# One block and one step list for every stage ahead of attention

### What is the reference?

```python
def reference(x, ...):                      # x: 4 x 128 x 32 x 32, float32; T = 1024 tokens per batch
    x = nonlocal(x)                         # th, ph, g = 1x1 convs to 64 channels; softmax(th'ph) g; conv back; + x
    t = tokens(x)                           # 4 x 1024 x 128
    t = t + attention(layernorm(t))
    t = t + ffn(layernorm(t))               # 8 experts, top 2, hidden 341
    return from_tokens(t)

def attention(x, ...):                      # 16 heads of 64 (32 nope + 32 rope), value width 32
    cq, ckv = rms(x @ Wcq), rms(x @ Wckv)   # latents of 48 and 32
    q  = [cq @ Wq_nope, rope(cq @ Wq_rope)]
    k1 = [ckv @ Wk_nope, rope(x @ Wk_rope / 16)];  v1 = ckv @ Wv
    idx = sort(top_k(x @ W_imp, 256));  sel = x[idx]
    ks = rope_half(sel @ Wsel_k);  vs = sel @ Wsel_v
    kw = rope_half(x @ Wwin_k);    vw = x @ Wwin_v
    g = softmax(mean(x @ Wgate))
    return (g0 * attn(q, k1, v1, causal) + g1 * attn(q, ks, vs) + g2 * attn(q, kw, vw, window 64)) @ Wproj
```

### What was edited?

The three blocks of each iteration and the loop over the batches are gone; there is one block with one list of steps for all four batches, written out. The list begins with the nonlocal layer and the norm of batch 0. Then come, for each batch b, two stretches: first the early steps of b merged with five window-key jobs and the eight window-value tiles of b; then the nonlocal layer and norm of b+1 merged with the other 15 jobs (three window-key, eight query, four selected-key) and two value tiles of b. `merged` deals the second list out between steps of the first in proportion to assumed costs. The normed input has two copies, one for each parity of the batch; the one-hot matrices of the gather lie in the copy that is free. Nonlocal work is confined to banks 0 to 3: the exact scores use two banks instead of four, and the maxima are turned once over all eight tiles instead of twice over four. The early steps keep their arithmetic, and wait on counts that grow with the batch.

```diff
     m.wsv = [sb(n, [C, NH * VD], F32R) for n in ("wsv_hi", "wsv_lo")]
 
     m.xnT = sb("xnT", [C, T])
-    m.xnh = sb("xnh", [C, T], F32R)
-    m.xnl = sb("xnl", [C, T], F32R)
+    m.xnh = sb("xnh", [C, 2, T], F32R)
+    m.xnl = sb("xnl", [C, 2, T], F32R)
     m.cqs = sb("cqs", [P, T], F32R)
     m.k1a = sb("k1a", [P, T], F32R)
     m.k1b = sb("k1b", [P, T], F32R)
...
-    m.scr = sb("scr", [P, 4, T], F32R)
+    m.scr = sb("scr", [P, 2, T], F32R)
...
-    m.mrows = [m.obuf[0:NT, 2 * T + CH + k * P:2 * T + CH + (k + 1) * P] for k in range(2)]
+    m.mrow = m.obuf[0:NT, 2 * T + CH:2 * T + CH + P]
...
-    with nc.Fori(0, B) as b:
-        nonlocal_block(nc, m, b)
-        normed(nc, m)
-        heads_block(nc, m, Kept(d, b), d["x_next"][b])
+    phase_block(nc, m, [Kept(d, b) for b in range(B)])
...
+def nonlocal_steps(b):
+    units = NC * NT
+    todo = [("proj", b, c) for c in range(NC)] + [("va", b)] + [("approx", b, t) for t in range(NT)] + [("turn", b)]
+    todo += [("score", b, 0), ("score", b, 1)]
+    for u in range(units):
+        todo += [("value", b, u)] + ([("score", b, u + 2)] if u + 2 < units else [])
+        if u % NT == NT - 1:
+            todo.append(("y", b, u // NT))
+    todo += [("wo", b, c) for c in range(NC)] + [("kept", b, "t2")] + ([("load", b + 1)] if b + 1 < B else [])
+    return todo + [("tokens", b, k) for k in range(2)] + [("stats", b)] + [("turnx", b, k) for k in range(2)] + \
+        [("pa", b, k) for k in range(2)]
+def early_steps(b):
+    names = ["squares", "spread", "latents", "low", "key"]
+    return [("early", b, name, 0) for name in names] + [("early", b, "count", t) for t in range(NT)] + \
+        [("kept", b, "k1")] + [("early", b, name, 0) for name in ("place", "gather", "chosen")]
+def head_steps(b, jobs, vals, last):
+    todo = []
+    for n, job in enumerate(jobs):
+        todo += fills(b, *job)
+        todo.append(("add", b) + job)
+        if last:
+            todo.append(("round", b) + last)
+        last = job
+        if vals:
+            todo.append(("vals", b) + vals.pop(0))
+    return todo + [("vals", b) + x for x in vals], last
+COST = {"proj": 3.0, "va": 2.0, "approx": 1.2, "turn": 2.0, "score": 0.5, "value": 0.9, "y": 1.0, "wo": 2.0, "tokens": 1.0,
+        "stats": 6.0, "turnx": 1.5, "pa": 1.5, "fill": 0.7, "vals": 0.7, "squares": 3.0, "spread": 1.0, "latents": 2.5,
+        "low": 2.0, "key": 12.0, "count": 2.6, "place": 5.0, "gather": 8.0, "chosen": 1.0}
+def cost(step):
+    return COST.get(step[2] if step[0] == "early" else step[0], 0.0)
+def merged(one, other):
+    total, whole = max(sum(map(cost, one)), 0.1), sum(map(cost, other))
+    todo, spent, given, at = [], 0.0, 0.0, 0
+    for step in one:
+        todo.append(step)
+        spent += cost(step)
+        while at < len(other) and given <= whole * spent / total:
+            todo.append(other[at])
+            given += cost(other[at])
+            at += 1
+    return todo + other[at:]
+def phase_steps():
+    keys = [("k", g, c) for g in range(NG) for c in range(NC)]
+    rest = [("q", g, c) for g in range(NG) for c in range(NC)] + [("s", g, 0) for g in range(NG)]
+    todo = nonlocal_steps(0)
+    for b in range(B):
+        one, last = head_steps(b, keys[:KEYS_EARLY], [("w", t) for t in range(NT)], None)
+        two, last = head_steps(b, keys[KEYS_EARLY:] + rest, [("s", t) for t in range(KEEP // P)], last)
+        two.append(("round", b) + last)
+        todo += merged(early_steps(b), one)
+        todo += merged(nonlocal_steps(b + 1), two) if b + 1 < B else two
+    return todo
+KEYS_EARLY = 5
+STEPS = phase_steps()
...
+    def onehot(self, b, t):
+        half, at = divmod(t, NT // 2)
+        return self.spare[b % 2][half][:, at * KEEP:(at + 1) * KEEP]
...
+def nonlocal_tensor(pe, m, s, step):
+    e, ps, b = m.views, m.ps, step[1]
+    kind = step[0]
+    if kind == "proj":
+        c = step[2]
+        if b > 0 and c == 0:
+            pe.wait_ge(s["x_loaded"], 16 * b)
+            pe.wait_ge(s["cq_lo"], 2 * b)
+            pe.wait_ge(s["sell_done"], b)
+        xc = e.x[:, c * CH:(c + 1) * CH]
+        pe.matmul(ps[:, c, :], m.wt2[:], xc, start=True, stop=True).then_inc(s["proj_ready"], 1)
+        pe.matmul(ps[:, 2 + c, :], m.wp2[:], xc, start=True, stop=True).then_inc(s["proj_ready"], 1)
+    elif kind == "va":
+        pe.wait_ge(s["lo_ready"], 4 * b + 1)
+        for t in range(NT):
+            mm = pe.matmul(ps[:, 0, t * CI:(t + 1) * CI], e.x[:, t * P:(t + 1) * P], m.wg[:], start=True, stop=True)
+        mm.then_inc(s["va_ready"], 1)
+    elif kind == "approx":
+        t = step[2]
+        if t == 0:
+            pe.wait_ge(s["hi_ready"], 4 * (b + 1))
+            pe.wait_ge(s["lo_ready"], 4 * (b + 1))
+            pe.wait_ge(s["va_done"], 2 * (b + 1))
+        if t >= 2:
+            pe.wait_ge(s["max_done"], NT * b + t - 1)
+        for c in range(NC):
+            mm = pe.matmul(ps[:, 2 * (t % 2) + c, :], e.th_a[:, t * P:(t + 1) * P], e.ph_a[:, c * CH:(c + 1) * CH],
+                           start=True, stop=True)
+        mm.then_inc(s["approx_ready"], 1)
+    elif kind == "turn":
+        pe.wait_ge(s["max_done"], NT * (b + 1))
+        pe.transpose(ps[0:NT, 0, 0:P], e.negm, m.ident[:]).then_inc(s["max_turned"], 1)
+    elif kind == "score":
+        u = step[2]
+        c, j = divmod(u, NT)
+        if u == 0:
+            pe.wait_ge(s["th_moved"], 16 * (b + 1))
+            pe.wait_ge(s["mrow_moved"], 16 * (b + 1))
+        if u >= 2:
+            pe.wait_ge(s["exp_done"], NC * NT * b + u - 1)
+        pe.matmul(ps[:, u % 2, :], e.ph_a[:, j * P:(j + 1) * P], e.th_a[:, c * CH:(c + 1) * CH], start=True, stop=False)
+        pe.matmul(ps[:, u % 2, :], e.ph_b[:, j * P:(j + 1) * P], e.th_b[:, c * CH:(c + 1) * CH], start=False, stop=True)\
+            .then_inc(s["s_ready"], 1)
+    elif kind == "value":
+        u = step[2]
+        c, j = divmod(u, NT)
+        pe.wait_ge(s["exp_done"], NC * NT * b + u + 1)
+        pe.matmul(ps[:, 2 + c, :], e.va[:, j, :], m.probf[:, (u % 4) * CH:(u % 4 + 1) * CH],
+                  start=(j == 0), stop=(j == NT - 1)).then_inc(s["pv_ready"], 1)
...
+def nonlocal_scalar(act, m, s, step):
+    e, ps, b = m.views, m.ps, step[1]
+    kind = step[0]
+    if kind == "proj":
+        c = step[2]
+        cc = slice(c * CH, (c + 1) * CH)
+        act.wait_ge(s["proj_ready"], 4 * b + 2 * c + 1)
+        act.activation(e.th_a[:, cc], ps[:, c, :], ACT.Identity, bias=m.bias[:, 0:1]).then_inc(s["hi_ready"], 1)
+        act.wait_ge(s["proj_ready"], 4 * b + 2 * c + 2)
+        act.activation(e.ph_a[:, cc], ps[:, 2 + c, :], ACT.Identity, bias=m.bias[:, 1:2]).then_inc(s["hi_ready"], 1)
+    elif kind == "score":
+        u = step[2]
+        n = NC * NT * b + u
+        act.wait_ge(s["s_ready"], n + 1)
+        if n >= 4:
+            act.wait_ge(s["pv_ready"], n - 3)
+        act.activation(m.probf[:, (u % 4) * CH:(u % 4 + 1) * CH], ps[:, u % 2, :], ACT.Exp).then_inc(s["exp_done"], 1)
...
+def nonlocal_vector(dve, m, s, step):
+    e, ps, b = m.views, m.ps, step[1]
+    kind = step[0]
+    if kind == "proj":
+        c = step[2]
+        cc = slice(c * CH, (c + 1) * CH)
+        if c == 0:
+            dve.memset(e.va[:, :, CI:2 * CI], 1.0).then_inc(s["va_done"], 1)
+            if b > 0:
+                dve.wait_ge(s["k1_kept"], 64 * b)
+        dve.wait_ge(s["hi_ready"], 4 * b + 2 * c + 1)
...
+                if step[0] == "load":
+                    sp.wait_ge(s["t2_done"], NC * b)
+                    sp.dma_start(m.x[:], d["x_next"][b - 1]).then_inc(s["x_loaded"], 16)
+                elif step[0] == "va":
+                    sp.wait_ge(s["hi_ready"], 4 * (b + 1))
+                    sp.dma_start(m.th_b[0:64, :].bitcast(F32), m.scr[0:64, 0, :].bitcast(F32)).then_inc(s["th_moved"], 16)
+                elif step[0] == "turn":
+                    sp.wait_ge(s["mrow_done"], b + 1)
+                    sp.dma_start(m.th_b[64:65, :].bitcast(F32), m.mrow).then_inc(s["mrow_moved"], 16)
+                elif step[0] == "kept" and step[2] == "t2":
+                    sp.wait_ge(s["t2_done"], NC * (b + 1))
+                    sp.dma_start(kept[b].t2, m.t2[:]).then_inc(s["t2_kept"], 16)
+                elif step[0] == "kept":
+                    sp.wait_ge(s["k1_copied"], 2 * (b + 1))
+                    sp.dma_start(kept[b].k1a, m.k1a[:].bitcast(F32)).then_inc(s["k1_kept"], 16)
+                    sp.dma_start(kept[b].k1b, m.k1b[0:HD].bitcast(F32)).then_inc(s["k1_kept"], 16)
+                    sp.wait_ge(s["v1_done"], b + 1)
+                    sp.dma_start(kept[b].v1, m.v1[:].rearrange("p t n -> p (t n)")).then_inc(s["k1_kept"], 16)
+                    sp.wait_ge(s["gates_done"], b + 1)
+                    sp.dma_start(kept[b].gates, m.gates[:]).then_inc(s["k1_kept"], 16)
+                elif step in HALVES_OF:
                     n = HALVES_OF.index(step)
                     if step[0] == "round":
...
```

(192 more changed lines are left out.)

317 lines of the change are left out of this document (107 added, 210 removed).

### What does the profiler show before the change?

How to read it: one execution, slowest core, us unless ns; L and a number is a source line. 1 busy time by engine, 2 the same in 40 slices (tenths; PEclk the granted TensorE clock), 3 DMA queues, 4 the chain that set the end, 5 groups by cost and what they waited for, 6 DMA issues and landing times. The chain is left out here.

```text
span 2936.4 us, 47406 instructions
## 1 busy us (share of the span) xinstructions
PE 2361.4 (80%) x16660; PEld 1563.1 (53%) x16660; DVE 1690.2 (58%) x3159; ACT 1219.0 (42%) x2665; POOL 536.5 (18%) x575
## 2 busy tenths in 40 slices
PE   5666766665499999799999799999899999630896
PEld 3444535443365666465666465666465665320785
DVE  4754847466455664555665555665555665450676
ACT  2323423233054554354554355455355455410442
POOL 0230504215000110100110100110100110136332
PEclk9777877877699999899999899999899999855997
DMA  2361715427846556446556446556546643241113
GB/s 91 139 243 36 288 58 211 170 89 293 183 102 131 122 125 128 106 102 136 122 119 126 106 104 137 127 109 126 115 104 131 132 104 73 91 84 48 48 51 109
DMA packets 222999, 361.11 MB, mean 123 GB/s; under 512 B 68810, under 2 KB 124717, under 8 KB 222384
## 3 DMA queue, kind: packets, MB, share of 16 engines
q1 hardware_dynamic: 218448, 349.72, 47.7%
q0 software_dynamic: 4320, 8.43, 0.9%
HBM read 230.10 MB, written 126.56 MB: 121 GB/s over the span
## 5 line engine op out<-in xcount | busy, mean ns | idle before, releaser
L1342 ACT ACTIVATE prob<-ps 128x512 f32<-128x512 f32 (+5 forms) x1600 | 637.5, 441 | 740.8 <-PE ps L1293 587.5
L1395 DVE TENSOR_REDUCE maxima<-ps 128x1 f32<-128x512 f32 (+3 forms) x768 | 387.1, 547 | 299.2 <-PE ps L1224 151.2
L1314 PE MATMUL ps<-prob,plain 128*32 128x512 f32 (+5 forms) x3200 | 512.1, 443 | 0.0
L1400 DVE TENSOR_REDUCE maxima<-ps 128x2 f32<-128x512 f32 (+1 forms) x512 | 294.5, 607 | 245.0 <-PE ps L1232 98.6
L1365 POOL TENSOR_TENSOR products<-products,sums 128x256 f32<-128x256 f32 x192 | 140.7, 733 | 1611.3 <-DVE sums L1386 1610.1
L1386 DVE RECIPROCAL sums<-sums 128x256 f32<-128x256 f32 x192 | 331.5, 1736 | 104.2 <-ACT sums L1353 104.2
L1285 PE MATMUL ps<-q1a_s,k1a_s 128*128 128x512 f32 (+3 forms) x768 | 303.1, 395 | 0.0
L1293 PE MATMUL ps<-q1b_s,k1b_s 128*128 128x512 f32 (+3 forms) x768 | 301.1, 393 | 0.0
L1314 PE MATMUL ps<-prob,v_s 128*32 128x512 f32 (+3 forms) x1536 | 284.3, 491 | 0.0
L1221 PE MATMUL ps<-k1a_s,q1a_s 128*128 128x512 f32 (+3 forms) x768 | 233.3, 372 | 8.7 <-DMA k1a_s<-k1ah_dram 8.3
L1285 PEld LDWEIGHTS ps<-q1a_s,k1a_s 128*128 128x128 f32 x768 | 147.1, 192 | 126.8 <-issue 118.1
(11 more groups left out here) (329 smaller groups left out, 4774.3 us busy)
## 6 DMA issues: line engine op xcount, KB each, us to landing
qh_dram<-pairs SPq DMA_DIRECT2D x96, 512.0 KB, 3.7
kwh_dram<-pairs SPq DMA_DIRECT2D x64, 512.0 KB, 2.7
qa_s<-qh_dram SPq DMA_DIRECT2D x128, 256.0 KB, 4.5
kwa_s<-kwh_dram SPq DMA_DIRECT2D x128, 256.0 KB, 7.6
q1a_s<-qh_dram SPq DMA_DIRECT2D x128, 256.0 KB, 4.7
qb_s<-qh_dram SPq DMA_DIRECT2D x64, 256.0 KB, 9.2
kwb_s<-kwh_dram SPq DMA_DIRECT2D x64, 256.0 KB, 10.0
k1a_s<-k1ah_dram SPq DMA_DIRECT2D x32, 512.0 KB, 6.8
```

The costliest lines, as they stand in the source:

```text
L1314: mm = pe.matmul(ps[at:at + VD, SCORES + k % 2, q0 - c * CH:q0 - c * CH + w], w_, m.prob[:, n % PROBS, h, 0:w], start=first, stop=True, sk ...
L1342: act.activation(m.prob[:, u % PROBS, h, 0:w], ps[:, turn % SCORES, 0:w], ACT.Exp, scale=SCALE).then_inc(s["exp_done"], 1)
L1395: ins = dve.tensor_reduce(partial[:, h, i, part:part + 1], bank[:, 0:w], AX, ALU.max)
L1400: ins = dve.tensor_reduce(negs[1 if kind == "max1" else 2][:, at:at + 2], bank.rearrange("p (i n) -> p i n", i=2)[:, :, 0:w], AX, ALU.max, ...
```

### How long did it take before?

| what | value |
|---|---|
| time, median of 3 runs | 2943.45 us (2938.68 to 2945.27) |
| profiled execution's own time | 2938.53 us |
| its span | 2936.4 us |
| busy over the span: PE, DVE, ACT, POOL | 80%, 58%, 42%, 18% |
| span from the first nonlocal matmul to the end of the last heads block | about 28 to 735 us |

### Did it help?

The kernel now needs 2.8% less time.

| | before | after |
|---|---|---|
| median time | 2942.52 us (4 runs) | 2860.12 us (4 runs, 2858.26 to 2862.42) |
| ratio, 95% interval | | 0.9721 (0.9704 to 0.9738) |
| span of the profiled execution | 2936.4 us | 2858.6 us |
| distance of two batches ahead of attention | about 176 us | about 150.5 us |

The account below looks back on a forecast made before the run. It took the part ahead of attention to be bound by stage order, not by an engine; its stretches summed to 631 us where 735 stood, 104 us less, with attention and experts unchanged: likeliest 2838 us, range 2795 to 2875.

Parts of the forecast that it names:

- That no engine limits the part, only the order of its stages: Ahead of attention: no engine is the bound but stage order; iterations 176 us apart, PE busy 116 and DVE 108 per batch.
- The first stretch: Early steps with five key jobs and value tiles, 15 of 68 fills: 44 us of DVE plus waits, estimated at 57 us.
- VectorE's 44 us: DVE time in early steps with their fills: 34 us for early steps plus 10 us for 15 fills.
- the waits of the early chain: In the early steps: waits added to DVE's 44 us, giving the estimated 57 us.
- The second stretch: Next nonlocal layer and norm merged with 53 fills: DVE 65 us, PE about 71, estimated at 84 us.
- the allowance for one order over two chains: Nonlocal layer, norm and 53 fills: late exponentials or maxima rows hold up fills too, so 84 us beside DVE's 65.
- The sum: Part ahead of attention: 28.7 + 62 + 3 x (57 + 84) + 57 + 60 = 631 us, where 735 stood.
- the other terms: Ahead of attention: start 28.7 us, batch 0's nonlocal layer and norm alone 62, last projections alone 60.
- Barriers and drains: Ahead of attention: the change removes barriers; named without a size of their own.
- The way to a slower kernel: One order blocks both chains: early steps 75 us, second stretch 119, period 194, kernel about 3014 us; slower: chance 0.04.

### Why the change gained, and why less than was forecast

**The cause.** The nonlocal layer and norm of batch b+1 now run among 15 projection jobs of batch b. A kernel with the same list, but with those jobs ahead of the nonlocal layer and not among it, took 2924.1 us where the change takes 2860.1, so the overlap is worth 64 us. The distance of two batches fell from 171.7 to 150.5 us, three times: some 47 us in which jobs ran alone went away, and the nonlocal layer and norm grew from 63.8 to 89.6 us. So a third of the work laid beside the jobs is hidden (21 of 62.9 us).

What each side leaves free for the other is seen in the kernel without the overlap. Its jobs alone move 406 GB/s with the DMA engines full, and ScalarE waits 71 us in four batches for query stores. Its nonlocal layer and norm move 56 GB/s. With both mixed ScalarE's wait is 18 us, all of it in the last projections. That the stores set the pace of jobs that run alone is read from these traces; no kernel with less to store was run.

The gain of 82 to 84 us adds up in three steps: one block in the old order saved 35.7 us (2943.7 to 2908.0), splitting the list so that only five jobs stand beside the early steps lost 16.1 us (2908.0 to 2924.1), and the overlap won 64.0 us. Only the overlap needs the split, so the two together are worth 48 us, and the one block the other 36. The direction and the place of the gain were forecast, and the time lay inside the range of 2795 to 2875 us, but the forecast of 2838 us was 22 us too low.

**That no engine limits the part, only the order of its stages.** This holds for the averages of the kernel before: PE 116 and DVE 108 us busy in a period of 176. But each part has its own limit. Before the change the jobs of a batch already waited for query stores (30 us of ScalarE in four batches). In the second stretch of the kernel after, VectorE is busy for 16.1 of 17.4 us in the approximate scores and PE for 33.8 of 33.8 us in the exact ones. With one matmul per fill, of two or three, the exact scores fell from 33.8 to 29.6 us and the approximate ones from 17.4 only to 17.2; with VectorE's operations on the fills cut to a quarter of the columns it was 33.8 to 33.5 and 17.4 to 14.4 us. Each of the two kernels took 2828 us where the change took 2860, so both engines count. The stores, which fill the DMA engines where the jobs run alone, are no term of the prediction.

The Trainium skill, page "Perfetto Trace Analysis", section "Optimization Strategy", says that a kernel whose most contended engine changes over time may gain from interleaving those regimes. The runs agree: interleaving won 64 us. They also show the limit: the jobs need PE and VectorE both, and in each score part of the nonlocal layer one of the two is nearly full.

**The first stretch: early steps with five jobs, put at 57 us.** It measured 60.9 us, four times: 16 us of the miss. The step had VectorE's 44 us right (it measured 43.0) and undersized the waits of the early chain, 18 us instead of 13. Those 18 us can't be filled for nothing: with three more jobs there the stretch grew to 68.1 us while the next shrank, and the kernel took 2858.2 us, no different.

**The second stretch: put at 84 us from 65 us of VectorE and 71 of PE.** It measured 89.3 to 90.1 us, 17 us over three batches. The work was sized nearly right (DVE 62.0, PE 73.4 us); what was too small was the allowance for one order over two chains. Against the kernel without the overlap the nonlocal projections grew by 2.2 us, the approximate scores by 4.0, the exact scores by 9.4 and the output projection and norm by 10.2 us. The growth of the exact scores is close to the time of the 44 matmuls added, which follow each other there every 0.23 us. The largest growth lies where no engine is full (DVE 21.3, PE 17.6 of 27.4 us), and what holds it up there was not isolated.

VectorE's idle time before the low parts, waiting for ScalarE's cast, rose from 37.7 to 91.9 us over the four batches, while that before the rope products fell from 65.3 to 31.3, so about 20 us were added on balance. Spreading the jobs differently brought nothing: with 11 of 20 fills taken out of the exact scores those lost 4.0 us, the norm gained 4.5, and the kernel took 2859.3 us.

The Trainium skill, page "PSUM — Partial Sum Buffer", section "Engine vs sequencer instructions", calls the queues of ScalarE, VectorE and GpSimd strict first-in first-out. The trace agrees: in the kernel with the old order in one block, PE began the nonlocal projections at 365.5 us, but ScalarE's first copy of one began at 369.18 us, behind casts that waited for stores (0.93 us before one of them).

**The sum.** It put the end of the part at 631 us where 735 stood. That mark lay 5.8 us behind the first instruction of attention (729.2 us); the same point after the change is 658.4 + 5.8 = 664 us: 16 us from the first stretches, 17 from the second, and the other terms cancel. Behind that point the kernel won another 7 us, about 5 of them before the first causal scores: the load of their keys held PE up for 2.8 us instead of 8.3.

**Barriers and drains.** The prediction named the barriers without a price. PE stood idle for 17 us per batch at the three block starts. One block in the old order shortened the period by 7 us only, from 175.3 to 168.7. Its nonlocal projections took 2.8 us longer, behind ScalarE's last casts of the jobs, and its two score parts 4.5 us, with two score banks and one turn of the maxima; which of these changes did it was not tried. So a drain that is still there without a barrier explains a part of what was not won, not most of it.

The 35.7 us of that kernel are in its profile 23 us at the first instruction of attention and 6 us behind it, of which the load of the causal keys is 5 (3.5 us of wait instead of 8.3). The rest is spread of the kernel before: its profiled execution took 2938.5 us, 5 less than the median of 2943.7 beside this run.

**The way to a slower kernel.** It supposed that early steps with fewer jobs still take 75 us and that the second stretch is the sum of its parts, 119 us. Neither came: 60.9 and 89.3 us.

### What carries over to other kernels?

When two stages are merged, don't compare their sum of busy times with the length of the merged stretch. Cut the host stage into its parts and ask in each which engine the guest work needs and whether it has room there. Here 53 fills were added to a 63 us stage in which VectorE was idle for 30 us, and it grew by 26 us; a third of the stage was hidden, not all of it. A busy share near 100% is not enough to say that a part is full: the exact scores showed it with and without guests, and only their growth of 9.4 us told what the guests cost.

Ask also what the guests wait for when they run alone. By the trace it was here the DMA engines, at 406 GB/s, and these are nearly idle in the host stage (56 GB/s). And look at what the guests leave behind: taking 15 of 20 jobs away from beside the early steps cost some 4 us per batch.
